# Experts with the tokens as the stationary operand, and turned copies made by transposing DMAs

**Profile.** One profiled execution on the slowest core, in us unless ns is written; L12 is line 12 of the kernel. 1 busy time (PEld: TensorE's weight loads), 2 busy tenths in 40 slices (PEclk: granted clock), 3 DMA queues, 4 the chain that ended last, 5 costly groups with the idle time before them and its releaser, 6 DMA issues.

```text
span 2125.7 us, 35097 instructions
## 1 busy us (share of the span) xinstructions
PE 2073.6 (98%) x13124; PEld 1301.3 (61%) x13124; DVE 1086.2 (51%) x2209; ACT 761.5 (36%) x2089; POOL 561.5 (26%) x623
## 2 busy tenths in 40 slices
PE   7799999999999999999999999999999999999999
PEld 6566666666666666544457777777775444444444
DVE  5777776677776766457443333333332433233333
ACT  5555555555555666531113333333321000000000
POOL 5523333333333353300023322333301210110101
PEclk9999999999999999999999999999999999999999
DMA  8211111111111231230233333333322420220202
GB/s 277 66 38 58 58 61 65 66 65 57 62 57 57 87 102 43 70 132 28 72 121 121 114 126 111 119 120 121 117 70 80 163 80 30 70 93 32 75 16 84
DMA packets 84904, 179.79 MB, mean 85 GB/s; under 512 B 9776, under 2 KB 15664, under 8 KB 84784
## 3 DMA queue, kind: packets, MB, share of 16 engines
q1 hardware_dynamic: 73264, 140.31, 19.4%
q0 software_dynamic: 11520, 37.76, 6.0%
HBM read 121.41 MB, written 56.62 MB: 84 GB/s over the span
## 4 chain that ended last, share of the span: by engine, by line
PE 84%; DVE 6%; issue 4%; ACT 3%; POOL 1%; DMA 1%; DVEq 0%; SPq 0%; ACTq 0%; POOLq 0%
PE score L781 15%; PE o L536 12%; PE score L689 10%; PE o L795 7%; PE p_bank L590 6%; PE p_bank L689 5%; PE m_bank L689 5%; PE o L702 5%; PE c_bank L549 3%; PE score L567 3%; DVE arena L1008 3%; PE t_bank L702 3%; PE c_bank L702 3%; PE t_bank L557 2%; PE p_bank L594 1%
## 5 line engine op out<-in xcount | busy, mean ns | idle before, releaser
L536 PE MATMUL o<-arena 128*128 128x512 bf16 x1536 | 355.0, 380 | 10.7 <-DVE arena L1008 10.7
L781 PE MATMUL score<-arena 128*128 128x256 bf16 (+1 forms) x2880 | 335.1, 272 | 2.8 <-DVE arena L1182 1.4
L781 PEld LDWEIGHTS score<-arena 128*128 128x128 bf16 (+1 forms) x2880 | 292.7, 106 | 43.8 <-issue 2.4
L536 PEld LDWEIGHTS o<-arena 128*128 128x128 bf16 x1536 | 148.6, 99 | 171.1 <-DVE arena L1008 16.1
L1396 POOL TENSOR_TENSOR arena<-arena 128x512 f32<-128x512 f32 x128 | 133.5, 1043 | 425.4 <-DVE arena L1024 423.6
L689 PE MATMUL score<-arena 128*128 128x512 bf16 x1056 | 237.2, 378 | 0.9 <-ACT arena L955 0.9
L833 ACT ACTIVATE arena<-score,arena 128x128 f32<-128x128 f32 x512 | 181.1, 367 | 158.3 <-DVE arena L1048 157.0
L1340 DVE TENSOR_TENSOR arena<-arena,score 128x256 f32<-128x256 f32 (+1 forms) x120 | 50.6, 422 | 307.3 <-ACT arena L977 307.3
L1008 DVE TENSOR_TENSOR arena<-p_bank,arena 64x512 bf16<-64x512 f32 (+1 forms) x184 | 127.0, 690 | 139.0 <-ACT arena L884 118.7
L1484 POOL TENSOR_TENSOR arena<-arena 128x1088 bf16<-128x1088 f32 x32 | 67.6, 2112 | 438.4 <-ACT arena L904 438.4
L590 PE MATMUL p_bank<-arena 128*128 128x256 bf16 x1536 | 179.9, 273 | 1.8 <-DVE arena L1008 1.8
(11 more groups left out here) (165 smaller groups left out, 3088.3 us busy)
## 6 DMA issues: line engine op xcount, KB each, us to landing
xrow_d<-arena SPq DMA_DIRECT2D x80, 256.0 KB, 2.0
arena<-w_expert SPq DMA_DIRECT2D x32, 544.0 KB
arena<-w_shared SPq DMA_DIRECT2D x22, 384.0 KB, 3.7
arena<-x SPq DMA_DIRECT2D x16, 512.0 KB, 4.4
arena<-x SPq DMA_DIRECT2D x32, 256.0 KB, 4.6
x_d<-arena SPq DMA_DIRECT2D x32, 256.0 KB, 2.0
xn_d<-arena SPq DMA_DIRECT2D x32, 256.0 KB, 4.5
xT_d<-arena SPq DMA_DIRECT2D x32, 256.0 KB, 2.1
```

Of the source, the lines that this page charges most:

```text
L536: mm = pe.matmul(o_bank[b % 2][:, :], lhsT=cT[:, a, h, :], rhs=M_w[:, w, 4 * hg + h, :], start=(hg == 0 and n == 0), stop=(hg == 3 and n = ...
L781: mm = pe.matmul(gu_bank[n1 % 2][0:IW[j], c * 256:(c + 1) * 256], lhsT=wx[e % 2][:, a, col:col + IW[j]], rhs=xgT[q % 2][:, w, t, :], start ...
```

**Old kernel.**

| | before |
|---|---|
| time, median of 3 | 2128.57 us (2127.42 to 2131.94) |
| the profiled execution: time / its span | 2127.52 us / 2125.7 us |
| busy: TensorE / VectorE / ScalarE / GpSimd | 98% / 51% / 36% / 26% |
| window 1100 to 1660 us (nearly the expert stage): TensorE busy / weight loads / VectorE / ScalarE / GpSimd | 556.5 / 418.4 / 205.9 / 167.1 / 156.1 of 560 us |
| the same window: granted TensorE clock, DMA share, rate | 1.00, 0.36, 115 GB/s |
| the chain that ended last | TensorE 84%, VectorE 6%, issue 4%, ScalarE 3%, GpSimd 1%, DMA 1% |

**Computes.**

```python
E, K, I, J = (8, 2, 352, 1408)           # experts, experts per token, widths
logits = einsum('td,de->te', x_flat, router)
topk_logits, sel = top_k(logits, K);  cw = softmax(topk_logits)
C = 1280                                  # slots of one expert
buf = zeros((E, C, d)).at[e_flat, safe_pos].set(x_flat[tok])     # gathered tokens
gate, up = split(einsum('ecd,edm->ecm', buf, w_up_gate), [I])    # E x 1280 x 512 by 512 x 704
out_buf = einsum('eci,eid->ecd', silu(gate) * up, w_down)        # E x 1280 x 352 by 352 x 512
y = sum over a token's two experts of cw * out_buf[e, slot]
shared = (silu(x @ Wg) * (x @ Wu)) @ Wd                          # width 1408
x = x + tanh(g_ffn) * (y + shared)        # x_flat here is the layer norm of x
```

**Modification.**

- The attention half writes one row of 2 x 512 bf16 (high half, low half) per token to `xn2_d`; it still turns the fp32 block on TensorE for the router's logits, but no `xT2_d` is written. The shared MLP's input is loaded from `xn2_d` by a transposing DMA of 512 rows.
- The expert stage goes by single tiles of 128 slots. A tile's 128 rows of 1024 bf16 are gathered, turned by a transposing DMA from SBUF to SBUF (`xgT`), and used as the stationary operand; the weights move, 352 columns per matmul. Gate and up have a bank each.
- The product silu(gate) * up then has tokens on the partitions. Its halves are written as rows (padded to 384 columns) and turned by a second transposing DMA (`hxT`). The down product comes two steps behind gate and up.
- Both kinds of transposing DMA are issued by SyncE among the other transfers. The shared MLP's piece 22, which stood around the start of the expert stage, moves behind the experts.

```diff
-        xg = [either[:, i * 1024:(i + 1) * 1024].rearrange("p (b n) -> p b n", b=2) for i in range(2)]
-        xgT = [halves(either[:, 2048 + i * 1024:3072 + i * 1024]).rearrange("p (l t n) -> p l t n", l=2, t=KT)
-               for i in range(2)]
-        hx = [halves(reuse(IT * 256)).rearrange("p (l j n) -> p l j n", l=2, j=IT) for _ in range(2)]
+        xg = [halves(either[:, i * D:(i + 1) * D]) for i in range(4)]
+        xgT = [halves(either[:, (4 + i) * D:(5 + i) * D]).rearrange("p (l t n) -> p l t n", l=2, t=KT)
+               for i in range(4)]
+        h_rows = [halves(reuse(IP)).rearrange("p (l n) -> p l n", l=2) for _ in range(2)]
+        hxT = [halves(reuse(IP)).rearrange("p (l j n) -> p l j n", l=2, j=IT) for _ in range(4)]
...
-        xt_bank = [t_bank, c_bank]
-        gu_bank = [score_bank[0], score_bank[1]]
         xd_bank = [o_bank[0], o_bank[1]]
 
 
         x1_d = nc.dram_tensor("x1_d", [NB, S, D], F32, kind="Internal").ap()
-        xn2_d = nc.dram_tensor("xn2_d", [NB, S, D], F32, kind="Internal").ap()
...
-        def run_experts(eng, step, first=-1):
-            for k in range(first, 3):
+        def run_experts(eng, step, first=0):
+            for k in range(first, 6):
                 step(k, None)
             with eng.Fori(0, 3) as it:
-                for k in range(3, 13):
+                for k in range(6, 6 + 2 * TPX):
                     step(k, it)
-            for k in range(33, NQ + 1):
+            for k in range(6 + 6 * TPX, NS + 3):
...
                     b = 2 * (k // 8 - 1) + m - 6
                     if within(b, NB):
                         wait(sp, ln_lo["l2"], b + 1, 4, it)
-                        sp.dma_start(xT2_d[at(b, 4, it)],
-                                     xT2[b % 2].rearrange("p l t n -> p (l t n)")).then_inc(xT2_out[b % 2], 16)
+                        sp.dma_start(xn2_b[at(b, 4, it)],
+                                     xn2_rows[b % 2].rearrange("p l n -> p (l n)")).then_inc(xn2_out[b % 2], 16)
                 if -12 <= k < -8:
                     load_m(2 * (k + 12) + 8)
                     load_m(2 * (k + 12) + 9)
@@ -391,6 +387,12 @@
                     load_wsh(k - FFN_FIRST + 1)
 
             x_g = x.rearrange("(g b) s d -> g s b d", b=2)
+            xn2_b = xn2_d.rearrange("(b s) n -> b s n", b=NB)
+            xn2_g = xn2_d.rearrange("(g r) n -> g r n", g=8)
+
+            def load_xs(g, it):
+                sp.dma_start_transpose(xs[g % 2].rearrange("p l t n -> p (l t) n"), xn2_g[at(g, 2, it)])\
+                    .then_inc(xs_in[g % 2], 16)
...
@@ -439,24 +441,25 @@
                 load_m(h)
             for k in range(-21, -12):
                 step(k, None)
-            xT2_g = xT2_d.rearrange("(g b) p n -> g p b n", b=4)
             for h in range(4, 8):
                 load_m(h)
             run_steps(sp, step, NU - 2)
             sp.wait_ge(scored, NU)
-            sp.dma_start(xs[0], xT2_g[0]).then_inc(xs_in[0], 16)
+            for p in range(2):
+                sp.wait_ge(xn2_out[p], 16 * 2)
+            load_xs(0, None)
             for k in range(NU - 1, LAST_STEP + 1):
                 step(k, None)
 
...
-                if within(q, NQ):
-                    for t in range(2):
-                        n = 2 * q + t
-                        wait(sp, xo_up, n + 1, 20, it)
-                        sp.dma_start(xrow_v[at(q // 5, 2, it), 2 * (q % 5) + t], xo[:, n % 4, :])\
-                            .then_inc(xo_out[n % 4], 16)
+                e = k // TPX + 1
+                if k >= 0 and e < E and k % TPX in (0, 2, 4, 6):
+                    load_wx(4 * e + k % TPX // 2, it)
+                i = k + 2
+                if within(i, NS):
+                    wait(sp, xg_in[i % 4], 16 * (i // 4 + 1), 80, it)
+                    if it is not None:
+                        sp.sem_inc(turn_begun, 1)
+                    sp.dma_start_transpose(xgT[i % 4].rearrange("p l t n -> p (l t) n"), xg[i % 4])\
+                        .then_inc(xgT_in[i % 4], 16)
+                i = k - 3
+                if within(i, NS):
+                    wait(sp, xo_up, i + 1, 20, it)
+                    sp.dma_start(xrow_v[at(i // TPX, 2, it), i % TPX], xo[:, i % 4, :]).then_inc(xo_out[i % 4], 16)
+                i = k - 1
+                if within(i, NS):
+                    wait(sp, xhl, i + 1, 20, it)
+                    if it is not None:
+                        sp.sem_inc(turn_begun, 1)
+                    sp.dma_start_transpose(hxT[i % 4].rearrange("p l j n -> p (l j) n"),
+                                           h_rows[i % 2].rearrange("p l n -> p (l n)")).then_inc(hxT_in[i % 4], 16)
 
             sp.wait_ge(gu_mm, 22)
-            sp.dma_start(xs[1], xT2_g[3]).then_inc(xs_in[1], 16)
+            load_xs(3, None)
...
-                if within(k, NQ):
-                    expert_gate_up(k, 0, it)
-                if within(k + 1, NQ):
-                    q = k + 1
-                    wait(pe, xg_in[q % 2], 32 * (q // 2 + 1), 160, it)
-                    wait(pe, xt_lo, 2 * q, 20, it)
-                    for t in range(KT):
-                        for b in range(2):
-                            mm = pe.transpose(xt_bank[t // 2][:, (t % 2) * 256 + b * P:(t % 2) * 256 + (b + 1) * P],
-                                              xg[q % 2][:, b, t * P:(t + 1) * P], ident_sb)
-                    mm.then_inc(xt_mm, 1)
-                if within(k, NQ):
-                    expert_gate_up(k, 1, it)
-                if within(k - 1, NQ):
-                    expert_down(k - 1, 0, it)
-                if within(k, NQ):
-                    expert_gate_up(k, 2, it)
-                if within(k - 1, NQ):
-                    expert_down(k - 1, 1, it)
-
-            def expert_gate_up(q, j, it):
-                e = q // 5
-                if j == 0:
-                    wait(pe, xt_lo, 2 * (q + 1), 20, it)
-                    if q % 5 == 0:
-                        wait(pe, wx_lo, 4 * (e + 1), 8, it)
-                n1 = 3 * q + j
-                wait(pe, xmul, n1 - 1, 30, it)
-                for c in range(2):
+                if within(k, NS):
+                    expert_gate_up(k, it)
+                if within(k - 2, NS):
+                    expert_down(k - 2, it)
+
+            def expert_gate_up(i, it):
+                e = i // TPX
+                if i % TPX == 0:
+                    wait(pe, wx_lo, 4 * (e + 1), 8, it)
+                wait(pe, xgT_in[i % 4], 16 * (i // 4 + 1), 80, it)
+                wait(pe, xmul, i - 1, 20, it)
+                for c, (banks, done) in enumerate(((gate_bank, xgate_mm), (up_bank, xup_mm))):
                     for n in range(3 * KT):
                         t, (a, w) = n // 3, PASSES[n % 3]
-                        col = t * 2 * I + c * I + j * P
-                        mm = pe.matmul(gu_bank[n1 % 2][0:IW[j], c * 256:(c + 1) * 256],
-                                       lhsT=wx[e % 2][:, a, col:col + IW[j]], rhs=xgT[q % 2][:, w, t, :],
-                                       start=(n == 0), stop=(n == 3 * KT - 1))
-                mm.then_inc(xgu_mm, 1)
-
-            def expert_down(q, b, it):
-                e = q // 5
-                n1 = 2 * q + b
-                if b == 0:
-                    wait(pe, xhl, 3 * (q + 1), 30, it)
-                wait(pe, xo_up, n1 - 1, 20, it)
+                        col = t * 2 * I + c * I
+                        mm = pe.matmul(banks[i % 2][:, 0:I], lhsT=xgT[i % 4][:, a, t, :],
+                                       rhs=wx[e % 2][:, w, col:col + I], start=(n == 0), stop=(n == 3 * KT - 1))
+                    mm.then_inc(done, 1)
+
+            def expert_down(i, it):
+                e = i // TPX
+                wait(pe, hxT_in[i % 4], 16 * (i // 4 + 1), 80, it)
+                wait(pe, xo_up, i - 1, 20, it)
                 for j in range(IT):
                     for n, (a, w) in enumerate(PASSES):
                         col = KT * 2 * I + j * D
-                        mm = pe.matmul(xd_bank[b][:, :], lhsT=hx[q % 2][0:IW[j], a, j, b * P:(b + 1) * P],
+                        mm = pe.matmul(xd_bank[i % 2][:, :], lhsT=hxT[i % 4][0:IW[j], a, j, :],
                                        rhs=wx[e % 2][0:IW[j], w, col:col + D], start=(j == 0 and n == 0),
                                        stop=(j == IT - 1 and n == 2))
                 mm.then_inc(xd_mm, 1)
 
-            expert_step(-1, None)
-            gate_up(22, None, (1,))
-            pe.wait_ge(h_mul, 23)
-            run_experts(pe, expert_step, 0)
-            pe.wait_ge(xo_up, 2 * NQ)
+            run_experts(pe, expert_step)
...
                     if within(b, NB):
+                        wait(act, xn2_ready, b + 1, 4, it)
+                        wait(act, xn2_out[b % 2], 16 * (b // 2), 32, it)
+                        act.copy(xn2_rows[b % 2][:, HI, :], xn2[:, b % 2, :]).then_inc(xn2_hi, 1)
```

(159 more changed lines are left out.)

53 lines of the change are left out of this document (23 added, 30 removed).

**Predicted.** TensorE was taken to bound the expert stage, as long as the new transfers keep up. Sum: 2128.6 - 48 (transposes) - 27 (gate and up) + 12 (stage's ends) = 2066 us, range 2048 to 2160 us.

**Outcome.** Change in run time: -2.4%.

| | before | after |
|---|---|---|
| time, median | 2128.67 us (4 runs, 2127.42 to 2131.94) | 2078.50 us (4 runs, 2076.07 to 2080.16) |
| the profiled execution: time / its span | 2127.52 / 2125.7 us | 2080.16 / 2078.2 us |
| busy: TensorE / VectorE / ScalarE / GpSimd | 98 / 51 / 36 / 26% | 96 / 49 / 34 / 28% |
| DMA packets, and those under 512 B | 84,904 and 9,776 | 257,551 and 190,640 |

The ratio is 0.9764, 95% interval 0.9752 to 0.9775: 50 us faster, where 63 us were forecast (2128.6 - 2066).

A forecast was written before the change was run, and what follows sets the result against it.

The forecast's parts named there:

- TensorE bounds the stage and the new transfers keep up: Expert stage, 1100 to 1660 us: TensorE busy 556.5 of 560 us, DMA engines 36%; a tile's transfers take about 5 us.
- The feared slow side: Expert stage: turning transfers far slower than plain, 8.5 us of queue a tile, kernel near 2250 us; slower given 0.24.
- The 320 transposes are worth 48 us: Expert stage: the 320 fp32 transposes leave TensorE, 24.0 + 24.0 = 48 us less.
- Gate and up are worth 27 us: Expert stage: 2880 matmuls of 256 columns, 335.1 us, become 1920 of 352 columns, 308 us; 27 us less.
- About 10 us lost at the start and 2 at the end: Expert stage's ends: first matmul near 1107 us and moved 5.5 us paid later, about 10; last turned product perhaps 2.
- The attention half does not change: Attention half: loses one ScalarE copy and one store that TensorE did not wait for; no term in the sum.

**Why the prediction was right, and where it missed.**

The main cause of the measured 50 us is that TensorE, which is busy nearly without a break in the expert stage before and after, has less to do for each tile of 128 slots: 5.52 us instead of 6.33, 65 us over 80 tiles. Of these, 35 us are the transposes that are gone and 29 us are gate and up, which need 8448 columns a tile instead of 9216 in fewer, longer matmuls. The 35 us were shown by putting the transposes back; the 29 us are read from the two timelines and were not tried by themselves. Some 17 us are given back at the two ends of the stage. That makes 48 us for the two profiled executions, whose spans differ by 47.5 us; the medians differ by 50.2.

- *"TensorE bounds the stage and the new transfers keep up"*: right. In the 420 us from 1120 to 1540 us TensorE was busy 418 us. With the turning transfers replaced by plain copies the kernel took 2077.25 us against 2078.50, and the stretch from the third tile to the last took 429.14 us in both, so turning costs the kernel nothing measurable there. It keeps up with little to spare: with the product's rows turned a second time the kernel took 2098.70 us. The feared slow side, turning transfers that need 8.5 us a tile and a time of 2250 us, did not come: the two turned transfers of a tile landed in 4.6 and 4.0 us (medians) while a tile took 5.5, so transfers overlapped, and with all else they kept the DMA engines busy 92% of the time. (In that slow case 80 tiles at the forecast pace were put at 486 us; at the prediction's 6 us a tile they are 480. Nothing else used the figure.)
- *"The 320 transposes are worth 48 us"*: too much, and the first of the two mis-sized terms. The 48 us were the groups' busy time (24.0 us for each of two groups of 160), in which the modelled end of each group overlaps the start of the next. By the starts, eight transposes take 0.88 us, 35 us in all. With four put back per tile each tile took 0.44 us longer, which is 35 us again, while their busy time still read 48.0 us (that kernel took 2119.92 us; about 6 us of its rise are, in the profiled execution, a pause elsewhere whose cause is open).
- *"Gate and up are worth 27 us"*: nearly right, 29 us. The estimate of 160 ns for a matmul of 352 columns came from busy times as well and should have been 149 ns, but the 116 ns taken for 256 columns was too high in the same way (110 ns), and the two errors nearly cancelled.
- *"About 10 us lost at the start and 2 at the end"*: the mechanism was right and the size too small, the second mis-sized term. The first expert matmul started at 1109.71 us, not 1107 (before: 1102.73): issuing the 1 MB turned load held SyncE for 4.2 us, and the first tile's turning landed 6.4 us after its own issue began. And the clock was not in the sum: after 14.5 us idle it had fallen to 0.50, and the first 24 matmuls took 6.2 us instead of 3.6. At the end the wait was 2.1 us, as forecast, but here too matmuls behind it ran at half clock, so that the shared MLP's piece 22, moved behind the experts, cost 7.0 us there and not the 5.2 us it takes at full clock (5.5 us were priced). Put together: 7.0 us later start, 7.0 us of moved work, about 5 us more inside the stage than 80 tiles at their pace (before: 508.4 - 40 x 12.66 = 2 us, after: 448.8 - 80 x 5.52 = 7 us), less 2 us elsewhere: 17 us against 12.
- That the loss at the start is one of order and not of capacity was shown by turning the first four tiles ahead of two 1 MB loads: the first expert matmul came 10.5 us earlier and the kernel took 2065.94 us, 12.6 us less. With the gap at the end filled by piece 22, the stretch from the first expert matmul to piece 23 took 5.0 us less; the kernel's time of 2073.54 us has an interval that overlaps the unchanged one's, so there the timeline is the evidence.
- *"The attention half does not change"*: right within what the traces tell. The last matmuls of the down product that both kernels run ahead of the experts began at 1093.98 us before and at 1094.36 us after.

So the sum read 75 - 12 where it was 65 - 17 in the profiled executions, both terms off the same way. The forecast time of 2066 us was 12 us low against the median of 2078.5, with the direction and the bound of the stage right. That the 27 us for gate and up came out close was luck, by two errors that cancelled.

**What to carry to other kernels.**

Where TensorE is the bound, price its work by the starts in the timeline of a steady stretch and not by the busy time of a group, which counts overlaps: here 110 ns and not 150 for a small transpose. Count the columns that a layout moves, too: here a block of 96 weight columns took as long as one of 128. When work moves from TensorE to a DMA queue filled in order, look at what stands in that queue when the stage begins and ends: the first tile's transfer has to be issued ahead of large loads that nobody waits for yet. An idle gap on TensorE costs itself and, in most of the gaps of 1.9 us and more around the expert stage, a slower clock behind it, so other work should stand in it.

**What the runs showed of the hardware.**

- Turning transfers from SBUF to SBUF used the DMA engines for 92% of a stretch in which plain copies of the same bytes used them for 64%, at the same 212 GB/s; SyncE took 1.24 us to issue one (256 KB) against about 0.5 us for a plain one, and 4.1 us (median) for a 1 MB turned load.
- The busy share of the DMA engines can pass 1 (1.08 with the third turning transfer, at 241 GB/s), so 0.92 did not bound what could still be added; that addition cost 20 us all the same.
- After 14.5 us without work the granted clock was 0.50 and the first 24 matmuls took 6.2 us instead of 3.6. Short gaps around and in the expert stage varied: behind waits of 1.91, 2.10, 2.11, 2.60, 2.87 and 3.26 us TensorE ran part of its next matmuls at the lower clock, behind one of 1.92 us and behind five of 1.2 to 1.5 us it did not.
- 24 matmuls of 256 columns with 96 weight columns took as long (2.64 us) as 24 with 128 (2.63 us).
